# Two attention bias rows, computed as columns and transposed

**Trace summary.** The page is one execution under the profiler, slowest core; times in us unless marked ns, Lnnn a source line. Parts: engine busy times, 40 slices in busy tenths (PEclk is TensorE's granted clock), DMA queues, the critical chain, the costliest instruction groups (busy, mean ns, idle before and its releaser), DMA issues.

```text
span 383.0 us, 6658 instructions; the slowest of 8 cores (379.8 to 383.0 us)
## 1 busy us (share of the span) xinstructions
PE 331.4 (87%) x2472; PEld 230.0 (60%) x2472; DVE 244.8 (64%) x552; ACT 178.4 (47%) x504; POOL 134.3 (35%) x136
## 2 busy tenths in 40 slices
PE   0999999998869999999768998468988798999993
PEld 0865565554435556775534787246666676778872
DVE  2347687784632654497975569986759956762544
ACT  1155665756255755763424323027145622733623
POOL 3123646534414264364932304470016602300000
PEclk9999999999986999999997899966999999999998
DMA  7999640000000000000000000000000000000001
GB/s 153 314 323 327 129 92 2 1 3 3 27 0 2 1 2 0 2 1 1 2 0 2 0 2 1 2 0 0 2 0 3 1 4 0 2 2 0 0 2 55
DMA packets 8145, 13.96 MB, mean 36 GB/s; under 512 B 3505, under 2 KB 7217, under 8 KB 7474
## 3 DMA queue, kind: packets, MB, share of 16 engines
q1 hardware_dynamic: 8114, 13.55, 12.4%
HBM read 13.02 MB, written 0.52 MB: 35 GB/s over the span
## 4 chain that ended last, share of the span: by engine, by line
PE 64%; DVE 21%; ACT 5%; issue 4%; POOL 3%; DMA 2%; SPq 0%; DVEq 0%; ACTq 0%; POOLq 0%
PE bank L583 8%; PE bank L602 7%; PE bank L691 7%; PE bank L618 7%; PE bank L707 6%; DVE av L1681 4%; PE bank L984 4%; PE bank L1009 4%; PE bank L555 2%; DVE nm L1514 2%; PE bank L567 2%; PE bank L673 2%; DMA fold_w<-in_wts_dram 2%; PE bank L957 2%; PE bank L719 2%
## 5 line engine op out<-in xcount | busy, mean ns | idle before, releaser
L1354 POOL TENSOR_TENSOR p<-p,rs 128x512 f32<-128x512 f32 x64 | 66.2, 1054 | 83.3 <-DVE rs L1521 83.3
L1114 ACT ACTIVATE p<-bank,nm 128x256 f32<-128x256 f32 x128 | 59.2, 474 | 48.4 <-DVE nm L1514 45.8
L1514 DVE TENSOR_REDUCE nm<-bank 128x2 f32<-128x512 f32 x64 | 42.1, 683 | 29.2 <-PE bank L583 29.1
L602 PE MATMUL bank<-wts,p 128*128 128x128 f32 x256 | 41.1, 287 | 9.6 <-POOL p L1354 4.8
L602 PEld LDWEIGHTS bank<-wts,p 128*128 128x128 f32 x256 | 28.1, 143 | 30.8 <-issue 15.6
L583 PE MATMUL bank<-c_d,q 64*128 64x256 f32 x256 | 38.1, 419 | 1.4 <-ACT p L1114 1.2
L618 PE MATMUL bank<-pt,v 128*64 128x256 f32 x256 | 36.2, 406 | 1.4 <-ACT pt L1128 0.8
L1371 POOL TENSOR_TENSOR rstd<-ve,nhalf 128x2 f32<-128x2 f32 x10 | 7.0, 703 | 75.2 <-DVE ve L1598 75.1
L583 PEld LDWEIGHTS bank<-c_d,q 64*128 64x128 f32 x256 | 24.1, 197 | 10.2 <-issue 7.8
L1528 DVE COPY pt<-bank 128x512 f32<-128x512 f32 x32 | 21.6, 684 | 11.1 <-PE bank L602 9.1
L1681 DVE TENSOR_TENSOR_SCAN av<-wsh,av 128x256 f32<-128x256 f32 x32 | 28.0, 915 | 0.0
(11 more groups left out here) (205 smaller groups left out, 616.4 us busy)
## 6 DMA issues: line engine op xcount, KB each, us to landing
wts<-in_wts_dram SPq DMA_DIRECT2D x4, 1856.0 KB, 20.7
x_d<-in_x_dram SPq DMA_DIRECT2D x4, 256.0 KB, 4.7
c_d<-in_ctx_dram SPq DMA_DIRECT2D x4, 256.0 KB, 6.8
wts<-in_wts_dram SPq DMA_DIRECT2D x1, 1024.0 KB, 12.1
fold_w<-in_wts_dram SPq DMA_DIRECT2D x2, 384.0 KB, 8.5
x_t<-in_x_dram SPq DMA_DIRECT2D x4, 128.0 KB, 6.0
sx<-in_ctx_dram SPq DMA_DIRECT2D x4, 128.0 KB, 13.3
out_dram<-xh SPq DMA_DIRECT2D x4, 128.0 KB, 1.8
```

The costliest lines, as they stand in the source:

```text
L602: last = tr(turn_bank(g, h)[:, kt * C + qt * P:kt * C + (qt + 1) * P], p0[:, h % 4, qt, kt * P:(kt + 1) * P], ident)
L1114: last = A(p0[:, h % 4, qt, :], ring(g, bank)[:, qt * C:(qt + 1) * C], ACT.Exp, bias=nm0[:, h % 4, qt:qt + 1], accum_out=rs0[:, h, qt:qt + 1])
L1354: GT(p0[:, h % 4], p0[:, h % 4], rs0[:, h].unsqueeze(2).to_broadcast([P, 2, C]), ALU.mult).then_inc(on(g, "l0_P"), 1)
L1514: V.tensor_reduce(nm0[:, h % 4, :], two(ring(g, RING_USE[g]["scores", n, h // 2] + h % 2)[:]), AX, ALU.max, negate=True).then_inc(on(g, "l ...
```

**Starting point.**

| what | value |
|---|---|
| median of 3 runs | 396.12 us |
| lowest and highest of them | 384.75 and 397.63 us |
| the profiled execution's own time | 384.82 us |
| its span on the slowest core | 383.0 us |
| spans of the 8 cores | 379.8 to 383.0 us |
| granted TensorE clock of the cores, mean | 0.956 to 0.965 |
| TensorE matmul busy | 331.4 us (87%) |
| TensorE weight load busy | 230.0 us (60%) |
| VectorE busy | 244.8 us (64%) |
| ScalarE busy | 178.4 us (47%) |
| GpSimd busy | 134.3 us (35%) |
| share of TensorE in the chain that ended last | 64% |
| share of VectorE in it | 21% |

**Computes.**

```python
def attention(q, k, v, mask):
    scores = jnp.einsum('bhqd,bhkd->bhqk', q, k) / jnp.sqrt(jnp.float32(HD))
    scores = scores * mask - 10000.0 * (1.0 - mask)
    probs = jax.nn.softmax(scores, axis=-1)
    return jnp.einsum('bhqk,bhkd->bhqd', probs, v)
ln_out = layernorm(hidden_states, ln1_s, ln1_b)
qkv = ln_out @ w_qkv + b_qkv
...
attn_out = ctx @ w_ao + b_ao
...
kv = encoder_states @ w_kv + b_kv
...
cross_out = ctx @ w_co + b_co
```

**Modification.** The bias rows are computed in another form. Each attention's row is computed as two columns of 128: the 128 x 128 weight blocks are the stationary operand and the values' bias column is the one moving column. VectorE adds the output biases, which now come as columns with the other constants. Then TensorE transposes the four columns into the row, and VectorE copies the row as before. The work has two steps on TensorE and two on VectorE, where it had one each; each engine's order gets one more M. On TensorE it comes one layer-0 scores piece (s) after the first.

```diff
-                  ... ("sa_bv", 2), ("ca_bv", 2), ("b1", 8), ("alpha", 1),
+                  ... ("sa_bv", 2), ("ca_bv", 2), ("sa_bo", 2), ("ca_bo", 2), ("b1", 8), ("alpha", 1),
...
-    brow_p=1, brow=1, qkv_p=6, q_T=2, k_bd=2, v_bd=2,
+    brow_p=2, brow=2, qkv_p=6, q_T=2, k_bd=2, v_bd=2,
...
     vector=(      # one M more
-        "...rwxMMMmmtMrqmmmrmmmrwrtmmtrqMM"
+        "...rwxMMMmmtMMrqmmmrmmmrwrtmmtrqM"
...
     tensor=(      # one M more
-        "...tstvMMstMtMsvtstvststvst..."
+        "...tstvMMstMtMsMvtstvststvst..."
...
+        bcol = sb("bcol", 2 * CT)
...
-                sp.dma_start(rows[0:1, :], rows_d).then_inc(ld_rows, 16)
+                sp.dma_start(row("b2"), rows_d).then_inc(ld_rows, 16)
...
                 for a in range(2):
-                    for t in range(CT):
-                        mm(R[0][2][0:1, a * C:(a + 1) * C], col(("sa_bv", "ca_bv")[a], t), w(("sa_o", "ca_o")[a], t), start=t == 0, stop=False)
-                    last = mm(R[0][2][0:1, a * C:(a + 1) * C], ones[0:1, 0:1], row(("sa_bo", "ca_bo")[a]), start=False, stop=True)
+                    for o in range(CT):
+                        for t in range(CT):
+                            last = mm(R[0][2][:, CT * a + o:CT * a + o + 1], w(("sa_o", "ca_o")[a], t)[:, o * P:(o + 1) * P], col(("sa_bv", "ca_bv")[a], t),
+                                      start=t == 0, stop=t == CT - 1)
+                last.then_inc(on(0, "brow_p"), 1)
+                yield
+                pe.wait_ge(*at(0, "brow", 1))
+                for i in range(2 * CT):
+                    last = tr(R[0][2][0:1, i * P:(i + 1) * P], bcol[:, i:i + 1], ident)
                 last.then_inc(on(0, "brow_p"), 1)
...
                 if g == 0 and a == 0:
-                    pe.wait_ge(*at(g, "brow", 1))
+                    pe.wait_ge(*at(g, "brow", 2))
...
                     masks()
                     yield
                     dve.wait_ge(*at(g, "brow_p", 1))
+                    bo = COLS["sa_bo"][0]
+                    V.tensor_tensor(bcol[:], R[0][2][:, 0:2 * CT], cols[:, bo:bo + 2 * CT], ALU.add).then_inc(on(g, "brow"), 1)
+                    yield
+                    dve.wait_ge(*at(g, "brow_p", 2))
                     V.tensor_copy(rows[0:1, 0:2 * C], R[0][2][0:1, :]).then_inc(on(g, "brow"), 1)
...
-    row = dict(sa_bo=l2["b_ao"], ca_bo=l2["b_co"], b2=l2["b2"])
-    rows = np.ascontiguousarray(np.concatenate([row[n] for n in ROWS])[None])
+    rows = np.ascontiguousarray(l2["b2"][None])
```

More of the change, by code:

```diff
@@ L65 @@
                   ("sa_s", 2), ("sa_b", 2), ("ca_s", 2), ("ca_b", 2), ("ml_s", 2), ("ml_b", 2),
-                  ("sa_bq", 2), ("sa_bk", 2), ("ca_bq", 2), ("ca_bk", 2), ("sa_bv", 2), ("ca_bv", 2), ("b1", 8), ("alpha", 1),
+                  ("sa_bq", 2), ("sa_bk", 2), ("ca_bq", 2), ("ca_bk", 2), ("sa_bv", 2), ("ca_bv", 2), ("sa_bo", 2), ("ca_bo", 2), ("b1", 8), ("alpha", 1),
                   ("even_head", 1), ("odd_head", 1)):
@@ L170 @@
     vector=(
-        "nnnnfqmmfmrfmwrmmttfqmrtmtmmrmttrmwtrmmtqrtmmtrnmmtmrntmnwtrmmtrtqmmxmrtmtrmmtrwmtnmtmrtmqttrmmtmrmtrwxMMMmmtMrqmmmrmmmrwrtmmtrqMM"
-        "mmrmmMMmrMMmrMxwmtmtrqmmMmrMmMMrMMMmMmMrMwtMMmmtMrMmmMrMMMMMMMxNNNMNNMNMNMNMNNMMMMNNNNMMNNMNNNNNNNNNMNNNNNNNMMMMNMNMMNNMMNNMMNNNMM"
-        "MNMNNMMMMMMMMMNNNNNNNMNNNMNNMMNNMNNMNMNNNNNMNNNNNMMNNMNMNMNMNMNMMNNMNNNNMNNMNNMNMNMNN"
+        "nnnnfqmmfmrfmwrmmttfqmrtmtmmrmttrmwtrmmtqrtmmtrnmmtmrntmnwtrmmtrtqmmxmrtmtrmmtrwmtnmtmrtmqttrmmtmrmtrwxMMMmmtMMrqmmmrmmmrwrtmmtrqM"
+        "MmmrmmMMmrMMmrMxwmtmtrqmmMmrMmMMrMMMmMmMrMwtMMmmtMrMmmMrMMMMMMMxNNNMNNMNMNMNMNNMMMMNNNNMMNNMNNNNNNNNNMNNNNNNNMMMMNMNMMNNMMNNMMNNNM"
+        "MMNMNNMMMMMMMMMNNNNNNNMNNNMNNMMNNMNNMNMNNNNNMNNNNNMMNNMNMNMNMNMNMMNNMNNNNMNNMNNMNMNMNN"
     ),
@@ L178 @@
     tensor=(
-        "nfnfsfssfsftststtsvstvtstvtststvsttsvtvtssvttnvsvntssvtttstsvsttvtsvsttstvtvstvtsvvttsvtstvMMstMtMsvtstvststvstvtstvvtsvtstMvsMtMs"
-        "tMvtMvstMsMvtstMtsMvsMtMMtsMMttvvtsMtvsvMtstMMtMvvttvMvNNMNMNMNNMNMNNNMNNMMNMNNNMNMNNMNNNNMNNNMMMNMMNMMMMMNMNNNMMNMNMNMMNNNMMMMNNN"
-        "NNNNMMNNMMNNMNMNMNNNNNNNNMNNMMNMNMNNMNNMNNMNNNMMNN"
+        "nfnfsfssfsftststtsvstvtstvtststvsttsvtvtssvttnvsvntssvtttstsvsttvtsvsttstvtvstvtsvvttsvtstvMMstMtMsMvtstvststvstvtstvvtsvtstMvsMtM"
+        "stMvtMvstMsMvtstMtsMvsMtMMtsMMttvvtsMtvsvMtstMMtMvvttvMvNNMNMNMNNMNMNNNMNNMMNMNNNMNMNNMNNNNMNNNMMMNMMNMMMMMNMNNNMMNMNMNMMNNNMMMMNN"
+        "NNNNNMMNNMMNNMNMNMNNNNNNNNMNNMMNMNMNNMNNMNNMNNNMMNN"
     ),
@@ L1895 @@
                ml_s=l2["ln3_s"], ml_b=l2["ln3_b"], sa_bq=l2["b_qkv"][:C], sa_bk=l2["b_qkv"][C:2 * C],
-               ca_bq=l2["b_q"], ca_bk=l2["b_kv"][:C], sa_bv=l2["b_qkv"][2 * C:], ca_bv=l2["b_kv"][C:], b1=l2["b1"], alpha=np.broadcast_to(l3["alpha"], (P,)),
+               ca_bq=l2["b_q"], ca_bk=l2["b_kv"][:C], sa_bv=l2["b_qkv"][2 * C:], ca_bv=l2["b_kv"][C:], sa_bo=l2["b_ao"], ca_bo=l2["b_co"], b1=l2["b1"], alpha=np.broadcast_to(l3["alpha"], (P,)),
                even_head=(half == 0).astype(np.float32), odd_head=(half == 1).astype(np.float32))
     cols = np.ascontiguousarray(np.concatenate([column(col[n] if n in col else l1[n]) for n in COLS], 1))
-    row = dict(sa_bo=l2["b_ao"], ca_bo=l2["b_co"], b2=l2["b2"])
-    rows = np.ascontiguousarray(np.concatenate([row[n] for n in ROWS])[None])
+    rows = np.ascontiguousarray(l2["b2"][None])
     def tiles(m):
```

**Estimate beforehand.** TensorE was taken to set the pace where the change acts; its -0.55 us against VectorE's 0.5 us longer hold gave about -0.2 us, so 395.9 us against 396.12, range 383.5 to 398.0.

**Outcome.** Run time went up by 1.7%.

The changed kernel is slower: the ratio of its runs to those of the kernel before is 1.0166, with a 95% interval of 1.0132 to 1.0200. At the 385 us of the kernel before that is 6.4 us. Its median over four runs is 391.73 us beside 390.81 us for the kernel before over four; both sets hold executions in which cores of one die ran at a lower clock for a reason outside the program, and the ratio leaves those out. The profiled executions compare directly: 391.52 us (core spans 385.4 to 389.7) against 384.82 us (379.8 to 383.0).

The account below looks back on a forecast made before the run.

Parts of the forecast that it names:

- a sum of -0.2 us: Bias stretch: TensorE gains half a microsecond, VectorE loses it; with a slight lead for TensorE, about -0.2 us in total.
- VectorE is held 0.5 us longer: VectorE's row copy, on a stretch the chain passes through: starts near 99.4 us where it started at 98.85.
- TensorE's terms: TensorE's bias work: sixteen matmul instructions 1.8 us, plus four transposes 0.6, minus the removed six matmuls' 2.95: -0.55 us.
- The strongest opposite case: VectorE's later copy delays normalisation and row maxima; all streams shift 0.5 us, plus up to 1.1 us wait: about 397.7 us.
- one engine's half microsecond pays for the other's: Bias stretch: TensorE gains half a microsecond and VectorE loses it, the chain following TensorE most of the time.

**Why the prediction was wrong.**

The forecast was no change (395.9 us, a sum of -0.2 us); the kernel became 1.66% slower, some 6.4 us. The measured 391.73 us lies inside the stated range of 383.5 to 398.0 us, but only because that range took in the whole spread of the runs before; the path that made the loss was not in the sum.

**The main cause.** The change added a step to group 0's main stream and gave VectorE the extra turn behind two row maxima and a copy. That pushed the first normalisation statistics of group 0 behind those three operations and behind a longer wait for TensorE's last bias step, now the transposes. GpSimd, which had the reciprocal root of these statistics queued ahead of a scaling of probabilities whose input had long been ready, stood for 6.3 us instead of 3.6 (core 0), and TensorE, waiting for the scaling, for 5.5 us instead of 1.8. Of this growth of 3.7 us, 2.65 is TensorE resuming later after the start of the bias matmuls (9.53 against 6.88); 0.47 is that it was done sooner with the bias work, and 0.60 that the turning of the context now stands behind the wait. With the statistics and the row copy exchanged on VectorE, and nothing changed on TensorE, the changed kernel took 385.06 us, a ratio of 0.9963 (0.9945 to 0.9980) to the kernel before. With the statistics put late in the old kernel, and none of the new work, the ratio was 1.0095 (1.0068 to 1.0123).

**The step that failed: "VectorE is held 0.5 us longer".** The prediction took VectorE's later copy as the only delay and passed it on at its own size. The difference in the orders of the two kernels, there to be read in the diff, was not used: before, three M's of VectorE (steps of group 0's main stream: masks, row copy, statistics) stood ahead of the letters "mmt" (two row maxima and the copy of turned probabilities); after, three still do, but they are the masks, the addition and the row copy, so the statistics are the fourth M and come behind the maxima and the copy. On core 0 that is 1.79 us (the statistics start 2.40 us after the row copy, not 0.61). The wait itself was mis-sized too: a copy 0.5 us later was forecast, and it came 0.95 us later after the start of the bias matmuls (4.07 against 3.12, medians of the cores), as the transposes also stand behind a turning of probabilities, of which only the scores were counted.

**The multiplication was not foreseen.** A delay of 2.7 us in the statistics made TensorE resume 2.65 us later, and the next scores piece 5.8 us later (16.38 against 10.54 after the start of the bias matmuls). Behind the gap TensorE worked at the lower granted clock: on core 1 the mean was 0.59 of 2.4 GHz between 106 and 112 us, where it had been 1.00. The kernel before has such a stretch too, a little later: 0.51 on core 1 between 112 and 118 us, where the changed kernel had 1.00. With eight unused matmuls put into the gap the next scores came 1.77 us earlier and the mean clock from 94 to 140 us was 0.96, above the 0.93 of the kernel before, but the ratio was still 1.0128 (1.0096 to 1.0160). So most of the loss is there without a lower clock; how much of the rest the clock makes is not settled, as that interval overlaps the changed kernel's. The Trainium skill, "TensorE: Matmul & The Clock Gate", section "What's actually happening", describes two levels of TensorE's clock, 1.2 and 2.4 GHz, the lower one after idling. The trace agrees: on core 0 four transposes took 0.66 us ahead of the gap and 1.11 us behind it. But the lower level also came where TensorE had not idled, as the last section shows.

**What was right.** TensorE's terms: sixteen instructions for the eight matmuls were forecast at 1.8 us and took 1.88; four transposes at 0.6 us took 0.60; the sum was to be -0.55 us and was 1.88 + 0.60 - 2.95 = -0.47. Whether this gain reaches the end of the kernel is not shown: with the exchange on VectorE the kernel was 0.37% faster than before, but there the statistics also start 1.45 us sooner than in the kernel before (2.28 against 3.73), and no run gave the old computation the same advantage. The strongest opposite case was also of the right kind, later normalisation and maxima behind the copy, but was sized at 1.6 us (397.7 us against 396.12) instead of 6.4, because it followed the delay on VectorE and not through GpSimd to TensorE. The idea that one engine's half microsecond pays for the other's was wrong: the time saved on TensorE fell into a gap in which it waited anyway.

**What stays open.** With the statistics ahead of the maxima but still behind the wait for the transposes, the ratio was 1.0145 (1.0079 to 1.0211), nearly that of both delays together. TensorE there resumed only 1.27 us later than before and lost the rest at the lower clock and in what follows; the split was not measured. In that run TensorE also kept its new order, with the turning of the context behind the wait; the statistics ahead together with TensorE's old order was not run. And the link through GpSimd is read from the traces, not tested: no run put the scaling ahead of the reciprocal root in GpSimd's order.

**What to carry to other kernels.**

When a step is added to a stream that is interleaved by hand, list what each engine's queue holds on both sides of it and follow the first consumer on every other engine: a late producer blocks not only its consumer but all that stands ready behind that consumer. Here the exchange of two operations on VectorE showed it (the ratio went from 1.0166 to 0.9963); the part of GpSimd is read from the traces. An operation that nobody needs soon, such as this row copy, goes behind the one that others wait for. Work removed from an engine counts only if the engine does not wait just behind it. The Trainium skill, in the table that heads "TensorE: Matmul & The Clock Gate", calls the queues of ScalarE, VectorE and GpSimd strict first in, first out. The trace agrees: GpSimd's scaling, with its reciprocal done at 96.28 us, began at 104.40, behind the reciprocal root of 103.74.

**What the runs showed of the hardware.**

Behind the matmuls with one moving column TensorE's granted clock fell on some cores although TensorE was occupied without a pause from the piece ahead of them on. In the changed kernel core 5 shows it (timeline of TensorE):

```profile
95.70 0.66 PE L603 MATMUL bank<-wts,p 128*128 128x128 f32 x4
96.28 0.65 PE L629 MATMUL bank<-y,wts 128*64 128x256 f32 x2
96.86 1.95 PE L741 MATMUL bank<-cols,wts 128*128 128x1 f32 x16
98.73 1.19 PE L584 MATMUL bank<-c_d,q 64*128 64x256 f32 x8
99.85 1.11 PE L603 MATMUL bank<-wts,p 128*128 128x128 f32 x4
```

The turning of 0.66 us takes 1.11 us two pieces after the sixteen instructions, ahead of any gap. Between 94 and 100 us the mean granted clock was below 1.00 on 3, 3, 4, 5 and 3 of the 8 cores in the five kernels with these matmuls (18 of 40, down to 0.77), and 1.00 on all 16 cores of the two kernels with the old ones. That the new matmuls are the cause is inferred from this count; no run isolated them. In the changed kernel the fall delayed the transposes, and lengthened VectorE's wait for them from 1.71 us to as much as 2.96 us on such cores. That this part of the clock's fall costs little by itself is suggested by the kernel with statistics and row copy exchanged, where four cores had it and the time was still 385.06 us.
